# Recurrent chunk loop: the two sums of carried outputs and state moved from VectorE to TensorE, their copies to ScalarE

### What does this kernel compute?

```python
x = x + attn(layernorm(x), ctx, ctx, igate..., fgate...)
x = x + moe(layernorm(x), w_router, w_gate, w_up, w_down)
# one head of attn:
log_D = where(lower_triangle, cs_i - cs_j, -inf) + ig_j      # cs: running sum of log_sigmoid(fg)
m = max_j(log_D);  C = (q @ k.T / sqrt(32)) * exp(log_D - m)
h = C / (max(|sum_j C|, exp(-m)) + 1e-6) @ v;  h = h * rsqrt(mean(h*h) + 1e-6)
```

### What does the change do?

- **State.** The state sum, before two 128x132 products over all head pairs with a mask afterwards, becomes eight products of 32 rows x 33 columns, one for each head, that land in the unmasked blocks. For the second and third chunk of a sequence a second product for each head adds the old state, decayed by a diagonal matrix (`dg`); ScalarE makes the diagonals, eight activations of 128x128 for each half of the sequences. The 1/sqrt(32) moves into `scaled_values`. ScalarE copies the sum out of PSUM; `update_state` on VectorE is gone. VectorE zeroes the PSUM tile once at the start.
- **Outputs.** The carried part is added into the own outputs' PSUM tile by a product with the identity (264 columns); ScalarE copies the tile out. VectorE keeps only the scaling (`carry`).
- **Order.** TensorE's step: own outputs of chunk s-1, state sum of s, early outputs of s, router, transposes, scores of s+1. ScalarE's step begins with the copy of the outputs of s-1, the squares, and the copy of the state of s. VectorE's `carry(s + 1)` stands at the end of its step.

```diff
 # ScalarE
+            def diagonals(f):
+                act.wait_ge(chdec_ready, f + 1)
+                for i in range(f * HB * G, (f + 1) * HB * G):
+                    for k in range(2):
+                        last = nc.scalar.activation(dg[:, 2 * i + k, :], ident, ACT.Copy, scale=chdec[:, i, k:k + 1])
+                last.then_inc(dg_ready, 1)
+            def copy_state(n):
+                k = n_state(n)
+                act.wait_ge(state_done, k)
+                if k > 2:
+                    act.wait_ge(early_done, k - 2)
+                nc.scalar.copy(state[:, k % 2].rearrange("p g w -> p (g w)"),
+                               pstate[:, 0:G * HG * H1]).then_inc(state_ready, 1)
+            def copy_outputs(n):
+                act.wait_ge(own_done, n + 1)
...
+                nc.scalar.copy(hs[:, n % 4].rearrange("p h d -> p (h d)"), own).then_inc(hs_ready, 1)
...
             decay_of(0)
+            diagonals(0)
             softplus_exp(1)
             for s in range(NT):
+                if s >= 1:
+                    copy_outputs(s - 1)
+                if s % 2 == 0 and s >= 2:
+                    squares((s - 2) // 2)
+                if s == NT - 1:
+                    squares(PAIRS)
+                if s % CH < CH - 1:
+                    copy_state(s)
                 if s + 1 < NT:
                     decay_of(s + 1)
...
+                if s == 5:
+                    diagonals(1)
                 if s + 2 < NT:
                     values(s + 2)
                 if s >= LAG:
...
-                if s % 2 == 0 and s >= 2:
-                    squares((s - 2) // 2)
 # TensorE
+            def own_outputs(n):
+                more = n % CH > 0
...
+                if more:
+                    pe.wait_ge(carried_ready, n_state(n - 1))
+                    nc.tensor.matmul(own, ident, carried[:].rearrange("p h d -> p (h d)"), start=True, stop=False)
                 for h in range(NH):
                     for t in range(HG):
...
-                                                ve[:, n % 4, h * H1:(h + 1) * H1], start=True, stop=True)
+                                                ve[:, n % 4, h * H1:(h + 1) * H1], start=not more,
+                                                stop=not more or h == NH - 1)
...
             def state_sum(n):
...
-                for g in range(G):
-                    last = nc.tensor.matmul(pstate[:, g * w:(g + 1) * w], ctxN[:, n, g * P:(g + 1) * P],
...
+                for h in range(NH):
+                    g, t = divmod(h, HG)
+                    o_ = pstate[t * HD:(t + 1) * HD, h * H1:(h + 1) * H1]
+                    last = nc.tensor.matmul(o_, ctxN[:, n, h * HD:(h + 1) * HD], vp[:, k % 2, h, :],
+                                            start=True, stop=(c == 0))
+                    if c > 0:
+                        last = nc.tensor.matmul(o_, dg[:, 2 * (b * G + g) + c - 1, t * HD:(t + 1) * HD],
+                                                state[:, (k - 1) % 2, g, t * H1:(t + 1) * H1],
+                                                start=False, stop=True)
...
             for s in range(NT):
                 if s >= 1:
-                    scores(s)
+                    own_outputs(s - 1)
                 if s % CH < CH - 1:
                     state_sum(s)
+                early_outputs(s)
                 if s >= LAG + 1:
                     if s > CHOSEN:
                         pe.wait_ge(cnt_read, (s - CHOSEN - 1) // CH + 1)
                     router(s - LAG - 1)
-                if s >= 1:
-                    outputs(s - 1)
                 if s >= LAG:
                     if s > LAG:
                         pe.wait_ge(log_ready, s - LAG)
                     transpose_x1(s - LAG)
+                if s + 1 < NT:
+                    scores(s + 1)
 # VectorE
-                if s % CH < CH - 1:
-                    update_state(s)
-                if s >= 1:
-                    combine(s - 1)
...
+                if s + 1 < NT and (s + 1) % CH > 0:
+                    carry(s + 1)
```

More of the change, by code:

```diff
@@ L112, in build @@
         state = sb("state", [P, 2, G, HG * H1])
-        fresh = sb("fresh", [P, G * HG * H1])
+        dg = sb("dg", [P, 2 * B * G, P])
         tok = sb("tok", [P, 2, CH, P])
@@ L213, in build @@
             sem("own_done"), sem("early_done"), sem("state_done"), sem("state_ready"))
-        fresh_ready, carried_ready, hs_ready = sem("fresh_ready"), sem("carried_ready"), sem("hs_ready")
+        state_zeroed, dg_ready = sem("state_zeroed"), sem("dg_ready")
+        carried_ready, hs_ready = sem("carried_ready"), sem("hs_ready")
         sq_ready, z_ready, r_ready = sem("sq_ready"), sem("z_ready"), sem("r_ready")
@@ L541, in decay_of @@
                 last.then_inc(exp_done, 1)
+            def diagonals(f):
[13 more added lines that the diff above has]
+                act.wait_ge(own_done, n + 1)
+                if n >= 4:
+                    act.wait_ge(norm_step, n // 2 - 1)
+                nc.scalar.copy(hs[:, n % 4].rearrange("p h d -> p (h d)"), own).then_inc(hs_ready, 1)
             def squares(u):
@@ L607, in _ @@
                     copy_x1(s - LAG)
-                if s % 2 == 0 and s >= 2:
-                    squares((s - 2) // 2)
-                if s == NT - 1:
-                    squares(PAIRS)
                 if s >= LAG:
@@ L615, in _ @@
             n = NT - LAG
+            copy_outputs(NT - 1)
+            squares(PAIRS + 1)
             norm_x1(n)
@@ L618, in _ @@
             copy_x1(n)
-            squares(PAIRS + 1)
             copy_logits(n)
@@ L718, in _, with early_outputs @@
             gate_rows(1)
[L720 to L727, removed]
-                    for g in range(G):
[L729 to L732, removed]
+            def early_outputs(n):
+                if n % CH == 0:
+                    return
+                k = n_state(n - 1)
+                pe.wait_ge(state_ready, k)
+                if n == 1:
+                    pe.wait_ge(chdec_ready, 1)
+                if k > 1:
+                    pe.wait_ge(carried_ready, k - 1)
+                for g in range(G):
+                    w = HG * H1
+                    last = nc.tensor.matmul(early[:, g * w:(g + 1) * w], qT[:, g, chunk(n)],
+                                            state[:, k % 2, g, :], start=True, stop=True)
+                last.then_inc(early_done, 1)
+            def own_outputs(n):
+                more = n % CH > 0
                 pe.wait_ge(c_ready, n + 1)
@@ L749, in state_sum @@
                 k = n_state(n)
+                b, c = divmod(n, CH)
                 pe.wait_ge(vp_ready, k)
                 if k > 1:
-                    pe.wait_ge(fresh_ready, k - 1)
+                    pe.wait_ge(state_ready, k - 1)
                 else:
-                    pe.wait_ge(tok_ready, 1)
-                w = HG * H1
-                for g in range(G):
-                    last = nc.tensor.matmul(pstate[:, g * w:(g + 1) * w], ctxN[:, n, g * P:(g + 1) * P],
-                                            vp[:, k % 2, g * HG:(g + 1) * HG, :].rearrange("p h d -> p (h d)"),
-                                            start=True, stop=True)
+                    pe.wait_ge(state_zeroed, 1)
+                if c > 0:
+                    pe.wait_ge(dg_ready, b // HB + 1)
+                for h in range(NH):
[3 more added lines that the diff above has]
+                                            start=True, stop=(c == 0))
+                    if c > 0:
+                        last = nc.tensor.matmul(o_, dg[:, 2 * (b * G + g) + c - 1, t * HD:(t + 1) * HD],
+                                                state[:, (k - 1) % 2, g, t * H1:(t + 1) * H1],
+                                                start=False, stop=True)
                 last.then_inc(state_done, 1)
@@ L817, in _ @@
             pe.wait_ge(cnt_read, B - 2)
+            own_outputs(NT - 1)
             router(n - 1)
-            outputs(NT - 1)
             pe.wait_ge(log_ready, n)
@@ L876, in _ @@
             pe.wait_ge(slot_ready, B)
-            pe.wait_ge(fresh_ready, n_state(NT - 1))
+            pe.wait_ge(state_ready, n_state(NT - 1))
             for _ in range(18):
@@ L1049, in decay_scores, with carry @@
                                        op0=ALU.mult, op1=ALU.mult).then_inc(c_ready, 1)
-            def combine(n):
+            def carry(n):
                 b, c = divmod(n, CH)
[L1054 to L1067, removed]
+                k = n_state(n - 1)
+                w = tok[:, b // HB, c, R + b % HB * NH:R + (b % HB + 1) * NH].unsqueeze(2).broadcast_to([P, NH, H1])
+                dve.wait_ge(early_done, k)
+                if n >= 2:
+                    dve.wait_ge(own_done, n)
+                V.tensor_tensor(carried[:], early.rearrange("p (h d) -> p h d", h=NH), w,
+                                ALU.mult).then_inc(carried_ready, 1)
             def normalizer(u):
@@ L1101, in scaled_values @@
```

(5 more changed lines are left out.)

### Where does the old version spend its time?

The page is one execution under the profiler, slowest core; times in us unless marked ns, Lnnn a source line. Parts: engine busy times, 40 slices in busy tenths (PEclk is TensorE's granted clock), DMA queues, the critical chain, the costliest instruction groups (busy, mean ns, idle before and its releaser), DMA issues.

```text
span 266.3 us, 9612 instructions
## 1 busy us (share of the span) xinstructions
PE 200.6 (75%) x3892; PEld 154.5 (58%) x3892; DVE 171.2 (64%) x496; ACT 105.7 (40%) x285; POOL 126.1 (47%) x129
## 2 busy tenths in 40 slices
PE   0898886727774874994773749879988969999990
PEld 0898753414553553553442539768766757888860
DVE  3693937799869899999899860245544523655540
ACT  1247479946565775767533542001001100011010
POOL 6220034240284564425578456326645643676662
PEclk9999997975999799798899557999999997999996
DMA  7960079699997776241737944678999997311110
GB/s 204 349 178 18 5 310 318 214 287 223 327 282 275 235 264 200 76 137 42 242 118 216 396 173 164 148 186 262 336 321 308 291 351 219 86 31 25 37 29 18
DMA packets 37740, 52.59 MB, mean 197 GB/s; under 512 B 6435, under 2 KB 22314, under 8 KB 37696
## 3 DMA queue, kind: packets, MB, share of 16 engines
q1 hardware_dynamic: 35392, 47.86, 57.5%
q0 software_dynamic: 2304, 4.12, 4.7%
HBM read 40.92 MB, written 9.58 MB: 190 GB/s over the span
## 4 chain that ended last, share of the span: by engine, by line
PE 45%; DVE 20%; issue 10%; DMA 7%; POOL 6%; ACT 6%; SPq 3%; POOLq 1%; DVEq 0%; ACTq 0%
PE pq L861 16%; PE pq L870 12%; PE pq L710 5%; DMA decay<-mrows 4%; PE pown L654 3%; POOL small L433 3%; ACT decay L539 2%; POOL xbuf L425 2%; DMA rowsX<-in_x_dram 2%; DVE st L1143 1%; PE pq L695 1%; DVE decay L1046 1%; DVE rowsX L1139 1%; PE pown L845 1%; DVE hs L1135 1%
## 5 line engine op out<-in xcount | busy, mean ns | idle before, releaser
L472 POOL DMA_INDIRECT out_dram<-qkT x32 | 29.2, 911 | 38.2 <-DVE qkT L1287 37.9
L641 ACT ACTIVATE qkT<-pq 128x160 f32<-128x160 f32 x32 | 9.7, 303 | 85.0 <-PE pq L861 85.0
L409 POOL TENSOR_SCALAR_AFFINE_SELECT decay<-decay 128x1024 f32<-128x1024 f32 x16 | 18.6, 1163 | 47.3 <-DMA decay<-mrows 47.3
L710 PE MATMUL pq<-qm,qkT 128*128 128x512 f32 x64 | 37.8, 721 | 2.5 <-DMA qm<-qkT 2.5
L539 ACT ACTIVATE decay<-decay,tok 128x128 f32<-128x128 f32 x128 | 38.9, 387 | 1.2 <-POOL decay L409 1.2
L861 PE MATMUL pq<-qkT,W 128*32 128x80 f32 x1408 | 30.4, 239 | 3.3 <-issue 2.8
L1278 DVE TENSOR_TENSOR qkT<-pq,qkT 128x160 f32<-128x160 f32 x32 | 10.4, 325 | 34.1 <-ACT qkT L641 29.0
L433 POOL TENSOR_TENSOR small<-small,cst 128x16 f32<-128x16 f32 (+1 forms) x9 | 24.0, 2666 | 14.6 <-DVE small L1084 14.6
L861 PEld LDWEIGHTS pq<-qkT,W 128*32 128x32 f32 x1408 | 25.8, 113 | 5.5 <-issue 3.8
L464 POOL TENSOR_TENSOR qkT<-qkT 80x256 f32<-80x256 f32 x32 | 23.7, 740 | 5.6 <-DVE qkT L1264 5.1
L870 PE MATMUL pq<-W,qkT 128*80 128x256 f32 x88 | 24.7, 404 | 0.0
(11 more groups left out here) (154 smaller groups left out, 405.0 us busy)
## 6 DMA issues: line engine op xcount, KB each, us to landing
decay<-mrows SPq DMA_DIRECT2D x16, 512.0 KB, 5.5
W<-in_L_ffn_w_gate_dram SPq DMA_DIRECT2D x22, 256.0 KB, 3.4
W<-in_L_ffn_w_up_dram SPq DMA_DIRECT2D x22, 256.0 KB, 3.8
W<-in_L_ffn_w_down_dram SPq DMA_DIRECT2D x22, 256.0 KB, 4.7
xbuf<-xinit SPq DMA_DIRECT2D x1, 2600.0 KB, 13.8
qkT<-xbuf SPq DMA_DIRECT2D x7, 325.0 KB, 5.1
qm<-qkT SPq DMA_DIRECT2D x64, 32.0 KB, 3.4
out_dram<-base SPq DMA_DIRECT2D x16, 128.0 KB, 3.0
```

The costliest lines, as they stand in the source:

```text
L409: nc.gpsimd.affine_select(out=v, in_=v, compare_op=ALU.is_ge, fill=NEG, base=0, pattern=[[0, NH], [1, P]], channel_multiplier=-1).then_inc ...
L472: nc.gpsimd.indirect_dma_start(out=out_rows, out_offset=bass.IndirectOffsetOnAxis(ap=erow[0:C, d % NR, D + 3:D + 4].bitcast(U32), axis=0), ...
L710: last = nc.tensor.matmul(pq[:, 2 * (n % 2) + g, :], kT[:, g, chunk(n)], qm[:, n % 2, g].rearrange("p h i -> p (h i)"), start=True, stop=True)
```

### What were the times without the change?

| what | before |
|---|---|
| device time, median of 3 (lowest to highest) | 267.39 us (266.57 to 267.91) |
| profiled execution: its time / its span | 268.21 / 266.3 us |
| busy over the span: TensorE, VectorE, ScalarE, GpSimd | 75%, 64%, 40%, 47% |
| 65 to 84 us: VectorE busy / ScalarE busy / granted clock | 15.68 of 19.00 us / 9.21 us / 0.94 |
| 84 to 103 us | 17.31 of 19.00 us / 16.16 us / 0.91 |
| 103 to 126 us | 21.68 of 23.00 us / 14.32 us / 0.91 |
| 126 to 146 us | 17.78 of 20.00 us / 8.86 us / 0.93 |
| VectorE addition of own and carried outputs (128x264) | 0.43 us |
| VectorE state update: masked sum / with decay (two more) | 0.43 us / 1.05 us |
| ScalarE copy of 128x256 out of PSUM | 0.37 us |
| TensorE, early outputs of a chunk (2 x 132 columns) | 0.64 us |

### Faster or slower?

Run time went up by 13.1%.

The changed kernel takes 301.35 us (median of 4 runs, 301.24 to 304.07) against 266.98 us (4 runs, 266.15 to 267.91): a ratio of 1.131, with an interval of 1.124 to 1.139. The profiled execution took 301.24 us; its span grew from 266.3 to 299.4 us, by 33.1 us.

A forecast was written before the change was run, and what follows sets the result against it. The prediction took a ring between ScalarE and TensorE to bound the loop: 22 us over ten turns, perhaps 3 us for diagonals, about 1 us back in the tail, giving 291 us, range 278 to 305.

The forecast's parts named there:

- the ring: Loop from chunk 5: ScalarE's exponentials and TensorE's scores in one ring, mean about 8.7 us against 6.5, 22 us in ten turns.
- The rival: Follow-up runs' loop: added work and lower clock cost the time however ordered; within 4 us of 301; no chance given.
- the low clock: TensorE's scores after idling: 3.35 us instead of 1.88 in a third of the turns, mean turn about 8.7 us.
- the rest of it: One ring turn without the low clock: exponentials to transposes, transposes, scores, own outputs, identity addition, copies; 8.1 us against 6.5.
- the first five steps: Steps before the ring holds, from chunk 5 on: no ring loss forecast there, only the diagonals, perhaps 3 us.
- the diagonals: ScalarE's sets of eight diagonals: 2.4 us each time, adding perhaps 3 us.
- The gain on VectorE: VectorE in the loop: about 1.1 us a step freed, a gain of up to 10 us, but the ring closes.
- The tail: After the loop: gives back about 1 us.

### Why was the prediction right, and where its sum was short?

**The main cause.** The change made the kernel slower, 301.35 against 266.98 us, because its new order of instructions puts ScalarE's exponentials and TensorE's scores into one ring, in which each piece waits for the one before it: own outputs, their copy on ScalarE, the exponentials, the normalized rows, TensorE's transposes, the scores, and again own outputs. One turn takes 8.61 us where a step of the kernel before took 6.52, and ten turns lose 20.9 of the 33.1 us by which the span grew. The scores in these turns took 28.1 us against 23.8 before, so about 0.4 of the 2.09 us a turn can be put down to their lower clock, and most of the rest to the length of the ring. With all the work kept and only the scores issued before the transposes (behind the early outputs), the turn is 6.37 us and the kernel takes 281.35 us; with all the work kept and only the exponentials computed before the copies, it is 6.71 us and 283.83 us. The rival, that the added products and copies cost the time, is thereby out for these steps: with the same instructions a turn took no longer than a step before, 6.37 against 6.52 us.

**The ring was forecast, and its turn met, in part by luck.** The prediction named this ring from the order of the two programs and put a turn at about 8.7 us, 2.2 us over the 6.5 us of before, 22 us in ten turns. Measured: 8.61, 2.09 and 20.9 us. At the full clock the parts were as the profile before had them: exponentials to transposes 110.09 - 106.70 = 3.4 us, scores 1.88 us, own outputs 0.77 us, the identity product 0.61 us. But two terms of the turn were off, in opposite directions: the cost of the low clock was put too small, and the rest too large.

**The low clock was sized too small.** It was expected in a third of the turns, which is 0.5 us a turn (8.1 + 0.5 is 8.6 and not quite the 8.7 that the prediction states); seven of ten score products took 2.84 to 3.58 us instead of 1.88. The ten took 28.1 us together, 9.3 us more than ten times 1.88. The turn was none the less right, because the rest of it was shorter than forecast, (86.1 - 9.3) / 10 = 7.7 us in place of 8.1. A full turn at the full clock took 8.02 us, but the first chunk of a sequence has no identity product and the last no state sum and copy; that these account for the difference was not measured. The low clock went with the ring: with the scores moved out of it, TensorE's waits for ScalarE before the transposes fell from 26.8 to 10.6 us in ten turns, the ten score products took 1.88 to 2.12 us, and the mean granted clock of these turns rose from 0.86 to 0.91.

**The step of the prediction that failed: the first five steps.** The prediction let the ring begin at chunk 5 and added 3 us for the diagonals ahead of it. Measured were 10.5 us up to TensorE's first transposes of normalized rows, in step 5 (83.77 against 73.23 us). These 7.5 us more are the largest part of the 10 us by which the time came out over the forecast of 291 us, though inside its range. Followed along the trace, the 10.5 us are three pieces. The query transfer for chunk 5 landed so that its scores started at 72.24 instead of 69.76 us, 2.5 us later. They ran at the low clock, 3.78 instead of 1.98 us, which is 1.8 us. From their end to the transposes it took 7.75 instead of 1.49 us, 6.3 us more: there the own outputs, the state copy, the exponentials of chunk 6 and the second set of diagonals (2.34 us) came one after the other, where the kernel before had computed these exponentials beside the scores.

What taking one piece away would give back is not settled. Moving the diagonals later left the first transposes at 83.11 us, moving the exponentials forward at 83.71 us, and moving the carry behind the gate operations as well at 83.63 us. In these three runs the scores of chunk 5 themselves started later, at 73.85, 73.85 and 74.54 us, behind a later transfer, and why it came later is open. The diagonals together with one of the other moves were not tried. With the scores moved out of the ring the first transposes still came at 84.31 us, 11.1 us later than before, which is about what that kernel still loses: 281.35 against 270.55 us for the kernel before, run beside it.

**The gain on VectorE.** About 1.1 us a step were forecast as freed on VectorE, and as lost to the ring. The additions and state updates that went were busy 12.2 us in the ten steps from 73 to 138 us, 1.2 us a step. VectorE was busy 57.89 of 65.00 us there before, and 41.06 of 86.00 us from 84 to 170 us after, where it waited 42.0 us for the early outputs, ahead of its carry. But even with the scores moved out of the ring the turn was 6.37 us, only 0.15 us under that of before: what VectorE gave up did not come back as time. What set the pace there is not shown; VectorE then waited 17.3 us for the early outputs, ScalarE was busy 48.20 of 64.00 us, and no line of the program has more than 11.1% of the chain of waits (ScalarE's exponentials).

The Trainium skill, in "Perfetto Trace Analysis", section "Identifying the Most-Contended Engine", advises to work on the engine with the highest occupancy first. In the loop before that was VectorE, and here its relief came with a kernel slower by 13%, since it was paid for with a longer chain between two others. The Trainium skill, on the same page, section "Optimization Strategy", asks of a gap which instruction it waits for. Here that leads to the ring: TensorE's gap of 3.88 us ends with ScalarE.

**The tail** was forecast to give back 1 us; from the eleventh transposes to the end it took 1.6 us more (129.5 against 127.9 us). The cause of that stays open.

### What carries over to other kernels?

When work moves between engines that each run their own program in order, write down for one step what each engine waits for and follow it round: if the walk comes back to where it began within one step, the sum of its pieces is a floor for the step, however little the engines are busy. Then look for the piece that needs none of the others, here the exponentials of the next chunk or the scores, and issue it before the wait rather than after it; and check that its new place isn't inside another ring, as the scores' first new place was. A profile in which no engine is busy over two thirds of a long stretch, and two of them wait for each other in turn, may have such a ring: here TensorE, the busiest, was busy 56.65 of 86.00 us.

### What was not expected of the hardware?

The many small products were cheap: the own outputs' 64 matmul records of 33 columns took 0.77 us, and the state sum's 16 records of 33 columns 0.40 us (from 105.19 us on), less than the 0.61 us of the four records of 132 columns that they replace. With the old state added in there are 32 records, and they took about 0.5 us (114.38 to 114.88 us). So the state sum in 32-row blocks cost TensorE no more than before; only its copy on ScalarE (0.36 us) stands in the ring.

Two changes that each helped alone, the scores issued ahead of the early outputs (293.93 us) and the exponentials computed ahead of the copies (283.83 us), gave 298.37 us together. The moved scores stood in a second ring, through VectorE's carry and score multiplication, where they took 3.78 us at the low clock in the first steps, and TensorE's first transposes came 11.2 us later than in the changed kernel (94.98 against 83.77 us). Why the turn was also longer than with the second change alone (7.40 against 6.71 us) is not settled.
